# Gate table computed directly behind the experts of the tiles; the down weights of four experts, not two, loaded after the first gather

### What is the reference?

```python
xf = _layernorm(x).reshape(1024, 256)
router_logits = xf @ w_gate.T                    # 8 experts
routing_weights = softmax_integer(router_logits) # exp by a table of 129 integers
top_w, top_i = top_k(routing_weights, 2)
top_w = top_w / top_w.sum(-1, keepdims=True)     # the two gates of a token
for e in range(8):
    h = silu(xf @ w1[e].T) * (xf @ w3[e].T)      # up: 256 -> 704
    out = out + combine[:, e:e + 1] * (h @ w2[e].T)  # down: 704 -> 256
```

### What was edited?

The wait of DVE for the first gather, ahead of the gate table, is taken out. SP now loads the down weights of the experts 1 to 3 ahead of its wait for the first gather and those of 4 to 7 behind it.

```diff
@@ SP
                 load_w2(0)
                 store_normed(1)
-                for e in range(1, E - 2):
+                for e in range(1, E - 4):
                     load_w2(e)
                 sp.wait_ge(row_in[0], 16)
-                for e in range(E - 2, E):
+                for e in range(E - 4, E):
                     load_w2(e)
@@ DVE
             v.tensor_scalar(tile_expert[:], te, float(E - 1), None, ALU.min).then_inc(experts_known, 1)
             dve.wait_ge(experts_known, 1)
-            dve.wait_ge(row_in[0], 16)
 
             lt = rt_lut.rearrange("p (t n) -> p t n", t=NT)
```

### Where does the old version spend its time?

The page is one execution under the profiler, slowest core; times in us unless marked ns, Lnnn a source line. Parts: engine busy times, 40 slices in busy tenths (PEclk is TensorE's granted clock), DMA queues, the critical chain, the costliest instruction groups (busy, mean ns, idle before and its releaser), DMA issues.

```text
span 622.1 us, 9637 instructions
## 1 busy us (share of the span) xinstructions
PE 484.7 (78%) x3168; PEld 274.6 (44%) x3176; DVE 408.6 (66%) x586; ACT 342.1 (55%) x519; POOL 281.1 (45%) x274
## 2 busy tenths in 40 slices
PE   3534887787866799999999999077888888985465
PEld 1111333332353477666776666063333333752234
DVE  2879999999985511111533333665888885499995
ACT  2494888688845222222233225835899997216362
POOL 0003788788503999996444000749521111700042
PEclk9555999999987899999999999559899999997586
DMA  8900000000098311003113103310000000000001
GB/s 311 386 0 1 0 2 0 0 2 0 0 347 343 123 43 43 18 18 111 35 35 102 35 18 111 111 32 0 3 3 1 0 0 3 1 1 0 1 25 43
DMA packets 12229, 35.87 MB, mean 58 GB/s; under 512 B 1720, under 2 KB 8000, under 8 KB 10656
## 3 DMA queue, kind: packets, MB, share of 16 engines
q1 hardware_dynamic: 10320, 30.25, 13.0%
q0 software_dynamic: 1872, 5.11, 2.9%
HBM read 30.24 MB, written 5.11 MB: 57 GB/s over the span
## 4 chain that ended last, share of the span: by engine, by line
PE 45%; DVE 15%; ACT 6%; issue 4%; DMA 3%; POOL 2%; ACTq 0%; DVEq 0%; POOLq 0%
PE ps L811 13%; PE ps L835 10%; PE ps L923 4%; ACT work L1319 4%; PE ps L822 3%; PE ps L913 3%; DVE weights L1762 2%; POOL weights L554 1%; PE ps L908 1%; DMA weights<-expert_rows,slots 1%; DVE stats L1404 1%; PE ps L1100 1%; PE ps L1006 1%; PE ps L874 1%; DVE weights L1566 1%
## 5 line engine op out<-in xcount | busy, mean ns | idle before, releaser
L481 POOL TENSOR_TENSOR weights<-weights,work 128x1024 f32<-128x1024 f32 x31 | 73.2, 2362 | 73.5 <-DVE weights L1501 72.4
L811 PE MATMUL ps<-weights,work 128*128 x552 | 90.8, 320 | 0.0
L1762 DVE TENSOR_REDUCE weights<-ps 128x1024 f32 (+1 forms) x64 | 78.0, 1226 | 16.6 <-PE ps L908 16.4
L1691 DVE TENSOR_TENSOR work<-work,ps 128x704 f32<-128x704 f32 x23 | 20.4, 887 | 93.4 <-PE ps L811 93.4
L695 PE MATMUL ps<-weights,constants 128*128 128x512 f32 x128 | 62.7, 613 | 17.3 <-POOL weights L481 17.3
L1501 DVE TENSOR_TENSOR_SCAN weights<-weights,ps 128x1024 f32<-128x1024 f32 x32 | 73.2, 2286 | 2.8 <-ACT weights L1160 0.2
L1319 ACT ACTIVATE work<-ps 128x512 f32<-128x512 f32 x128 | 70.1, 600 | 8.8 <-PE ps L913 8.2
L835 PE MATMUL ps<-weights,work 128*128 (+1 forms) x276 | 67.8, 387 | 0.8 <-ACT work L1249 0.8
L811 PEld LDWEIGHTS ps<-weights,work 128*128 128x128 f16 x552 | 52.5, 97 | 31.9 <-issue 0.9
L1246 ACT ACTIVATE work<-ps 128x384 f32<-128x384 f32 x23 | 11.3, 491 | 99.9 <-PE ps L822 99.9
L835 PEld LDWEIGHTS ps<-weights,work 128*128 128x128 f32 (+1 forms) x276 | 49.5, 188 | 14.8 <-issue 8.7
(11 more groups left out here) (263 smaller groups left out, 973.1 us busy)
## 6 DMA issues: line engine op xcount, KB each, us to landing
weights<-in_w SPq DMA_DIRECT2D x8, 1408.0 KB, 13.9
weights<-in_w SPq DMA_DIRECT2D x8, 768.0 KB, 9.4
expert_rows<-work SPq DMA_DIRECT2D x23, 128.0 KB, 1.7
work<-in_ffn_w SPq DMA_DIRECT2D x2, 1024.0 KB, 5.4
weights<-in_late SPq DMA_DIRECT2D x1, 1536.0 KB, 7.0
resid<-in_x SPq DMA_DIRECT2D x1, 1024.0 KB, 8.0
weights<-in_bc_select SPq DMA_DIRECT2D x1, 1024.0 KB, 10.1
normed_rows<-work SPq DMA_DIRECT2D x2, 512.0 KB, 7.7
```

The costliest lines, as they stand in the source:

```text
L481: nc.gpsimd.tensor_tensor(state[k % 4], state[k % 4], crow[k % 2], ALU.mult).then_inc(prod_done, 1)
L811: last = mm(ps[:, 2 * m + h, 0:IC], xgt[b][:, (2 * px + k) * P:(2 * px + k + 1) * P], w13h[:, bass.ds(e, 1), m, k, h * IC:(h + 1) * IC, pw ...
L1762: v.tensor_reduce(rows[:, 2 * half:2 * half + 2, :, 24], ps[:, 2 * half:2 * half + 2, :].rearrange("p j (t k) -> p j t k", t=2), AX.X, ALU ...
```

### How long did it take before?

| what | value |
|---|---|
| time, median of 3 runs | 621.23 us (620.27 to 621.61) |
| profiled execution: its time, its span | 623.97 us, 622.1 us |
| mean granted TensorE clock | 0.897 |
| PE, DVE, ACT, POOL busy, share of the span | 78%, 66%, 55%, 45% |
| chain that ended last: up products (L811), down products (L835) | 13%, 10% of the span |
| load of one expert's down weights | 768 KB, 9.4 us to landing (median of 8) |
| gathers of rows (L508), issue to landing | 2.8 / 3.5 / 5.8 us (least, median, most) |

### Did it help?

Change in run time: -0.77%.

The kernel after takes 616.26 us (median of 20 runs, 614.64 to 620.26) against 621.2 us before (20 runs), a ratio of 0.9923 with a 95% interval of 0.9905 to 0.9941. By the ratio that is 4.8 us less (3.7 to 5.9); the two medians lie 4.9 us apart.

What follows compares the result with a forecast made beforehand. The prediction took nothing there to be bound by throughput, with PE waiting for the first gather. Its terms, 1.6 + 1.2 + 0.4 = 3.2 us, took 621.2 to 618.0 us, range 615.8 to 620.9.

Steps and rivals of the forecast that it cites:

- the first term of the forecast: At PE's wait for the first gather: two loads fewer empty the queue about 4 us earlier, 1.6 us off PE's path.
- DVE's wide passes beside POOL's descriptors: At the first gather's issue: a little allowed for DVE's company in a landing near 199.5 us.
- The table's move takes 1.2 us off the first tile: At the first tile's product after silu: the gate table, begun at 195.2, is done by about 204, 1.2 us less.
- The shorter pause keeps 0.4 us worth of clock: At the first tile's start: a shorter pause may keep part of the clock, 1.00 after the fillers, counted as 0.4 us.
- The held-back weights land near 210 us and do not bind: Ahead of the first down product at about 213 us: four late loads, 3.1 MB, land near 210 and should not bind.
- What is won reaches the end: From the first down product on: PE runs without waits through the tiles, so what is won should reach the end.

### Why was the prediction right in direction, and where its steps missed?

Forecast were 618.0 us, 3.2 us less than before, in a range of 615.8 to 620.9. Measured were 616.26 us, 4.8 us less. The main cause is the first term of the forecast, the traffic of weight loads ahead of the first gather. With less of it the gather lands 2.9 us sooner, and most of what else was won at the first tiles came with the early landing: with four experts' down weights held back and the gate table left where it was, the kernel took 4.7 us less (ratio 0.9925, interval 0.9892 to 0.9958), as much as with the whole change; with the gate table moved alone the ratio was 0.9985 (0.9954 to 1.0015), no difference that these runs resolve. The local stretch below runs from DVE's write of `token_of` to the start of the second tile's down products, each time in one profile: 30.7 us before, 25.1 after.

- *The gather lands 1.6 us earlier, since the queue is empty when it is issued.* The mechanism is right, the size too small. Its issue to landing went from 5.8 to 2.95 us in the chain of waits, 2.9 us less, and stands at 4.1 us with three experts held back. I had set something aside for DVE's wide passes beside POOL's descriptors. They cost the first gather nothing: its issue took 1.15 us beside them and 1.16 without. The second gather's issue took 1.89 us for 0.95, and nothing waited for that one. The gather landed 2.9 to 3.3 us after the loads' queue had fallen below half its rate in the four kernels where it met the loads, and 2.9 to 3.0 us after its issue in the four where next to none were left: it behaved as if it stood behind them. The loads thinned at 197.8 us in the kernel before, sooner than the 198 to 199 us that I had read, since what runs there is mostly the gathers' own traffic. The wait that is left lies in the last packets: with three experts held back, 45 of the gather's 48 packets had run 1.2 us before it landed, while a last trickle of load packets ran on. (With more fillers in the kernel before, the trickle outlasted the landing, so the two are not tied in every case.) The Trainium skill, "DMA: Bandwidth & Descriptors", section "Queues, rings and completion order", has each DMA engine take turns between its queues packet by packet, and puts typically 9 to 17 descriptors into such a packet. If each load transfer of 6144 bytes in the trace, 0.24 us long, is one descriptor, a turn lasts 2 to 4 us (an estimate from that page's figure and this duration). So the late landing does not contradict the rule, and whether the rule is its reason is not shown.
- *The table's move takes 1.2 us off the first tile.* The product of the halves does follow silu 1.15 us sooner than before, but the move is not what brings it. With the table left behind the gather and four experts held back, the table took 6.3 us instead of 8.8 and was through before silu, and the product followed silu at once. An early gather lands while POOL is still issuing gathers; the table's two wide products then take 1.23 us each. In the kernel before, where the gather landed late, they ran beside POOL's splitting of the weights and took 2.48 and 1.83 us. The Trainium skill, "SBUF — State Buffer", section "Who interferes with whom", says that a VectorE instruction with two SBUF inputs contends with a GpSimd instruction that reads SBUF. By that rule these two products contend with the splitting, and the trace agrees, 2.48 against 1.23 us.
- *The shorter pause keeps 0.4 us worth of clock.* This term was mis-sized most. In the kernel before, the first tile's up products (4.52 us), the transposes of its h (1.54) and the second tile's up products (4.65) ran with the clock at 0.50 for part of the time; after, with the clock at 1.00, they took 3.90, 0.87 and 3.94. That is 2.0 us in these three rows, of one profile each; two other kernels lost the clock behind a second pause of the same length, so not every execution need show it. I had counted only the first pause, and the second, between the first up products and the transposes of h, shrank as well, from 3.5 to 2.3 us.
- *The held-back weights land near 210 us and do not bind.* This step failed, by 0.35 us: they landed at 212.6 us, and the first down product waited that long for them. The forecast counted in times of the kernel before, and in the profile after everything from the write of `token_of` on lies 1.3 us later, so that near 210 us there is about 211.3 here. Counted from the gather's landing, 10 us were forecast and 13.1 measured. The first load packet ran 1.0 us behind the landing, most of the 3.1 MB took 9 us beside the later gathers, and the rest thinned out slowly: the DMA share is 0.64 from 209 to 211 us and 0.30 from 211 to 213. PE also reached the down product sooner than forecast, 17.3 us behind the write of `token_of` instead of 18.9. With six experts held back PE waited 3.5 us at this place, lost its clock, and the time was 6.7 us longer than with four. Four already waits a little.
- *What is won reaches the end.* Right: 5.6 us at the second tile, 5.6 at the last down product, and 4.8 in the whole time, whose interval (3.7 to 5.9) holds 5.6.

The sum by rows at the first two tiles is 2.9 (gather) + 1.15 (product behind silu) + 2.0 (clock) - 0.35 (weights) = 5.7 us, and the local stretch shows 5.6.

What stays open is how much of the 4.8 us the clock is worth on its own. The kernels run filler matmuls, whose results nobody reads, while PE would wait. Twelve fewer in the kernel after cost 1.8 us at the first tiles, and 24 more in the kernel before brought 1.4 us there; neither shows in the whole time (ratios of 0.9916 against 0.9923, and of 1.0002 against 1), with intervals of about 1.9 us to either side. Open too is whether the moved table adds anything: the local stretch with the weights held back alone was 24.6 us, no longer than the 25.1 of the whole change. The two profiled spans, 8.9 us apart, overstate the change.

### What carries over to other kernels?

A gather that everything waits for should find no loads still queued: count the bytes that are still streaming when it is issued, and issue what is needed later behind it, up to the point where that becomes the next wait. A term that belongs to one engine's late finish may vanish by itself once an upstream landing moves, if it then runs beside other work; so each part of a change is worth running alone. Look at the clock in every stage behind a pause that shrinks, not only in the first.

### What did the runs show of the hardware?

- One 128-row gather took 5.8, 4.1 and 2.9 us from issue to landing as none, one and two of the loads of 768 KB ahead of it were moved behind it (loads at about 400 GB/s), and 3.0 us as four were. Where it met the stream, it landed 2.9 to 3.3 us after the loads' queue had fallen below half its rate, although most of its own packets had run well before: in the kernel with three experts held back 45 of 48 by 199.2 us, with the landing at 200.4.
- A gather issued among loads need not wait for the end of their stream: with six experts held back, the fourth gather was issued at 201.9 us and landed 7.1 us later, while the DMA engines, with the loads, still moved 421 GB/s from 209 to 211 us.
- A pause of PE of 2.3 us was followed by a clock of 1.00 in four kernels (after; four held back alone; six held back; after without fillers) and of 0.50 in two (table moved alone: second up products 5.50 us; three held back: 5.17 us). The length of the pause alone does not tell which. I had expected it to.
- POOL's issue of a gather beside a wide VectorE product took 1.89 us instead of 0.95 when the product had started 0.16 us earlier. The first gather's issue, which started together with a product, took 1.15 us, and 1.16 with no product beside it.
